# First cross attention of a decoder kernel: values kept on chip, maxima over two banks, score units of 512 columns

## The chip, the cores and the metric

The kernel runs on one core of a Trainium2 chip. The metric is the device time of one execution in microseconds; the time before is the median of three runs. The engines are named as the profile names them: PE (TensorE, matmuls; PEld its weight loads), DVE (VectorE), ACT (ScalarE), POOL (GpSimd) and SP (SyncE, which issues all the DMAs here).

## The reference, cut to what matters

A decoder of two layers for a batch of 4 sequences of 256 rows and 128 channels, with a context of 1601 rows of 64 channels a sequence. The second part of the first layer adds a causal self attention and a cross attention over the context, both with 16 heads of 8 channels. The change touches the cross attention.

```
scale = np.float32(1.0 / np.sqrt(D))                  # D = 8, H = 16, B = 4
...
qc = _heads(x @ Wcq + bcq)                            # (4, 16, 256, 8)
kc = _heads(cross_input @ Wck + bck)                  # (4, 16, 1601, 8)
vc = _heads(cross_input @ Wcv + bcv)
attc = jnp.einsum('bhqd,bhkd->bhqk', qc, kc) * scale
y = y + jnp.einsum('bhqk,bhkd->bhqd', jax.nn.softmax(attc, axis=-1), vc)
y = y.transpose(0, 2, 1, 3).reshape(x.shape[0], T, C)
return y @ Wp + bp
```

## The kernel before

The program is a row of stages; each stage is one or more blocks in which every engine has its own list of instructions, and at a block's end all engines meet. Semaphores order the engines inside a block. For the part in question the stages are, in this order: `stage_project` (`p1`: queries, keys and values of both attentions), `stage_context` (`c0`: keys and values of the context), `stage_attention` as `a1` (causal self attention), `stage_attention` as `ac` (cross attention), `stage_output`.

**Projections.** Each product is split into three bf16 parts whose sum is the fp32 value (names `p_full`, `p_rest`, `p_part`). SP stores the parts in DRAM, six copies in the order in which the bf16 products need them: 3 DMAs for each half of a unit (class `Scratch`, L340), 12 for the cross attention's queries `qc`, then 8 for the values of the self attention (L379).

**Context stage.** 16 units of keys (4 sequences, 4 pieces of about 400 rows) and 52 tiles of values. A key unit goes PE (L2005), ACT (first part, L2028), DVE (rest, L2042), ACT (second part, L2032), POOL (third part, L2065), SP (3 DMAs, six copies to `kc`, L340); the second ACT instruction of a unit stands behind the first one of the unit two later (`LAG = 2`), and the buffers are rings of four (`RING = 4`). A value tile goes PE (L2013), DVE (L2057, into the tile `c_vt`, 32 columns for each head of which 8 are values and the rest ones), SP (one DMA of 256 KB to `vc`, L379).

**Cross attention.** 16 steps, each for one sequence and four heads. For each step SP loads the queries twice (`ac_qz`, with two zero rows, for the maxima, and `ac_qb`, whose two extra rows take the shift), the keys `ac_kb` (with two rows of ones beside the shift rows) and the values `ac_vs`. Two heads lie on PE's rows 0 to 49 and 64 to 113, so that products of both can run side by side. PE makes scores for the row maxima, 32 slots of 401 columns a step (L652), each in one of two banks; DVE takes the maximum of each (L805) and, after 32, the maximum of four pieces (L811), its negative in two bf16 parts (L816, L818). PE turns these into rows (L670), ACT copies them into the queries (L865). Then PE makes the transposed scores, 13 groups of up to 1024 columns over two pairs of banks (L688), ACT their exponential (L877), PE weighs the values with them (L720; the ones in the values' tile give the denominators), ACT copies out (L884), PE spreads the denominators (L738), DVE inverts them (L830), POOL multiplies (L921).

The maxima slots of step s + 2 stand between the groups of step s, some ahead of the scores and some behind; the function `step` of the PE block lists them, and a loop with four steps in its body runs it. All of this stage's PE work stands in one list, so a slot that waits for DVE holds up the scores behind it.

## Time and profile before

| | us |
|---|---|
| median of 3 runs (2418.25 to 2421.07) | 2418.93 |
| span of the profiled execution | 2410.9 |
| projections `p1`, from 177 to 216 | 39 |
| context stage, from 216 to 303 | 87 |
| self attention, from 303 to 405.4 | 102.4 |
| cross attention, from 405.4 to 828 | 422.6 |

The profiled execution's own time is its span, 2410.9 us, and what lies around it; the median lies 8.0 us above the span. Over the whole span PE is busy 76%, DVE 52%, ACT 39%, POOL 21%. The limits differ from stage to stage, so each stage is read by itself: a row of the windows view gives, for one stretch, the busy time of every engine with its number of instructions, the clock that PE was granted (1.00 is 2.4 GHz and 0.50 is 1.2 GHz, and a mean lies between when both occur), and how busy the 16 DMA engines were. "PE busy" is the union of overlapping matmuls whose ends are modelled, so it says more of when PE had work than of how much it could still take.

### The profile page before, as it was taken

The numbers are of one execution on the slowest core, as the hardware profiler recorded it, in microseconds if no ns is written. First come the engines' busy times: TensorE is split into PE (matmuls) and PEld (weight loads), VectorE is DVE, ScalarE is ACT, GpSimd is POOL, SyncE is SP. The second block draws the span as 40 slices with busy tenths as digits, with TensorE's granted clock in tenths as the row PEclk, the third lists the DMA queues.
The fourth block names the chain that finished last, engine by engine and source line by source line (L and its number), as shares of the span: only waits on it lengthen the run. The fifth ranks groups of instructions, "written<-read, shape, count | busy, mean of one in ns | idle before, by whom it ended". The sixth has DMA issues, their size and how long they took to land. (4 is left out here: it accounts for less than half of the span.)

```text
span 2410.9 us, 44614 instructions
## 1 busy us (share of the span) xinstructions
PE 1836.2 (76%) x16613; PEld 997.2 (41%) x16613; DVE 1245.8 (52%) x2710; ACT 940.5 (39%) x1346; POOL 512.0 (21%) x360
## 2 busy tenths in 40 slices
PE   2764376888888826998899589436888888897498
PEld 1542243233233423654356456312444444444365
DVE  2663267887788233335844357353555555551322
ACT  1432143266566522221155235221455555554133
POOL 2112112000000000002644100102554445543100
PEclk8885578688889857998999779765999999999699
DMA  8417922132322021100000000022221122110010
GB/s 230 109 40 204 291 56 68 47 82 59 77 56 68 15 93 39 35 30 0 1 1 2 1 1 2 18 65 48 49 46 40 38 49 47 40 33 1 18 35 26
DMA packets 172337, 130.36 MB, mean 54 GB/s; under 512 B 22212, under 2 KB 156556, under 8 KB 171660
## 3 DMA queue, kind: packets, MB, share of 16 engines
q1 hardware_dynamic: 172172, 128.07, 19.8%
q8 instruction: 114, 1.87, 0.3%
q14 instruction: 51, 0.42, 0.1%
HBM read 67.56 MB, written 40.78 MB: 45 GB/s over the span
## 5 line engine op out<-in xcount | busy, mean ns | idle before, releaser
L1842 DVE TENSOR_REDUCE ta_mxp<-ps 128x1 f32<-128x401 f32 x512 | 264.4, 569 | 267.0 <-PE ps L1757 264.2
L805 DVE TENSOR_REDUCE ac_mxp<-ps 128x1 f32<-128x401 f32 x512 | 273.1, 567 | 44.4 <-PE ps L652 38.3
L877 ACT ACTIVATE ac_prob<-ps 128x1024 f32<-128x1024 f32 (+1 forms) x208 | 210.2, 1023 | 106.9 <-PE ps L688 105.2
L1865 ACT ACTIVATE ta_prob<-ps 128x2048 f32<-128x2048 f32 (+1 forms) x112 | 196.5, 1755 | 121.8 <-PE ps L1797 121.8
L652 PE MATMUL ps<-ac_kb,ac_qz 50*128 50x401 bf16 x512 | 181.0, 380 | 39.5 <-DVE ac_mxp L805 15.1
L720 PE MATMUL ps<-ac_prob,ac_vs 128*32 128x256 f32 (+1 forms) x1664 | 146.9, 426 | 3.6 <-ACT ac_prob L877 3.5
L1793 PE MATMUL ps<-qxf,ta_k 32*128 32x256 f32 (+1 forms) x1664 | 134.7, 407 | 12.8 <-ACT ta_shiftT L1883 9.2
L1757 PE MATMUL ps<-ta_kb,ta_qb 96*128 96x401 bf16 x512 | 130.9, 356 | 13.3 <-DMA ta_kb<-ta_kh 12.6
L652 PEld LDWEIGHTS ps<-ac_kb,ac_qz 50*128 50x128 bf16 x512 | 48.5, 95 | 199.9 <-DVE ac_mxp L805 168.7
L2307 PE MATMUL ps<-xT,e_wi 128*128 128x512 f32 x256 | 117.2, 613 | 14.5 <-DMA e_wd<-in_e_down 11.0
L1929 POOL TENSOR_TENSOR yT<-ta_prob 128x1024 f32<-128x1024 f32 x40 | 94.1, 2351 | 141.6 <-ACT ta_prob L1865 117.4
L688 PE MATMUL ps<-ac_qb,ac_kb 50*128 50x256 bf16 (+1 forms) x832 | 118.2, 292 | 5.4 <-issue 4.1
L2317 PEld LDWEIGHTS ps<-e_wd,e_hid 128*128 128x128 f32 x1024 | 116.9, 192 | 7.6 <-issue 7.6
L1813 PE MATMUL ps<-ta_prob,ta_vs 128*32 128x256 f32 (+1 forms) x1664 | 117.5, 390 | 0.0
L2317 PE MATMUL ps<-e_wd,e_hid 128*128 128x128 f32 x1024 | 116.9, 275 | 0.0
L1929 POOL TENSOR_TENSOR z<-ta_prob 128x1024 f32<-128x1024 f32 x40 | 94.1, 2353 | 107.1 <-ACT ta_prob L1865 87.4
L2364 DVE SCALAR_TENSOR_TENSOR x<-ps,weight,x 128x128 f32<-128x128 f32 x128 | 36.0, 344 | 135.3 <-PE ps L2317 135.3
L921 POOL TENSOR_TENSOR oc<-ac_sums 128x256 f32 (+1 forms) x16 | 11.6, 724 | 401.0 <-DVE ac_sums L830 401.0
L1793 PEld LDWEIGHTS ps<-qxf,ta_k 32*128 32x128 f32 (+1 forms) x1664 | 66.3, 184 | 59.9 <-issue 36.9
L2356 DVE TENSOR_TENSOR e_hid<-e_gate,ps 128x512 f32<-128x512 f32 x64 | 43.7, 687 | 84.2 <-ACT e_gate L2333 84.2
L1067 POOL TENSOR_TENSOR turned<-turned,fenc 128x512 f32<-128x512 f32 x32 | 40.1, 1263 | 216.9 <-DVE turned L1054 216.8
L656 PE MATMUL ps<-a_kb,a_qb 96*128 96x128 bf16 (+1 forms) x256 | 48.0, 263 | 45.0 <-DMA a_kb<-k 44.0
(322 smaller groups left out, 3488.0 us busy)
## 6 DMA issues: line engine op xcount, KB each, us to landing
ta_kb<-ta_kh SPq DMA_DIRECT2D x128, 100.1 KB, 2.2
vc<-c_vt SPq DMA_DIRECT2D x48, 256.0 KB
ac_vs<-vc SPq DMA_DIRECT2D x16, 768.0 KB
ac_kb<-kc SPq DMA_DIRECT2D x32, 200.1 KB, 3.3
ta_kb<-ta_kl SPq DMA_DIRECT2D x64, 100.1 KB, 2.2
v<-p_vt SPq DMA_DIRECT2D x16, 256.0 KB
a_vs<-v SPq DMA_DIRECT2D x32, 128.0 KB
e_wi<-in_e_in SPq DMA_DIRECT2D x8, 512.0 KB, 3.5
```

Source lines behind the costliest of these rows:

```text
L652: ins = pe.matmul(o, qz[at:at + KR, buf, gg, qt * P:(qt + 1) * P], kb[at:at + KR, buf, 0, gg, k0:k0 + n], start=True, stop=True)
L688: ins = pe.matmul(o, kb[at:at + KR, buf, 0, gg, kt * P:kt * P + rows], qb[at:at + KR, buf, 0, gg, :], start=True, stop=True)
L720: ins = pe.matmul(o[:, q0:N], w, pr, start=(kt == 0 and not ones), stop=last, skip_group_check=True)
L805: v.tensor_reduce(o, i, AX.X, ALU.max).then_inc(scores_read.s, 1)
L877: a.activation(prob[0:rows, ring, 0:n], banks[0:rows, 0:n], ACT.Exp, scale=scale).then_inc(exp_done.s, 1)
L1757: pe.matmul(bank[:, 0:401], qb[:, s % 2, g, qt * P:(qt + 1) * P], kb[:, s % 2, g, c * 400:c * 400 + 401], start=True, stop=True).then_inc( ...
L1793: pe.matmul(k.ps[0:rows, 2 + g, (t % 2) * N:(t % 2 + 1) * N], k32[r, s % 4, t * P:t * P + rows], q[r, part(s), cols], start=True, stop=False)
L1813: ins = pe.matmul(o, w, prob[0:rows, n % 3, g, (t % 2) * N:(t % 2 + 1) * N], start=(t == 0 and not ones), stop=(t == KT_CTX - 1), skip_gro ...
L1842: v.tensor_reduce(mxp[:, qt * G + g, c:c + 1], k.ps[:, turns.bank(slot), 0:401], AX.X, ALU.max).then_inc(scores_read.s, 1)
L1865: a.activation(prob[0:rows, n % 3, :, 0:w], k.ps[0:rows, 2:6, 0:w], ACT.Exp, scale=scale).then_inc(exp_done.s, 1)
L1929: g_.tensor_tensor(both[m % 2].rearrange("p (g n) -> p g n", g=G), prob[:, n % 3, :, 0:N], prob[:, n % 3, :, N:2 * N], ALU.add).then_inc(a ...
L2317: ins = pe.matmul(k.ps[:, 4 + c, t * P:(t + 1) * P], hid[:, f, (c * 4 + t) * P:(c * 4 + t + 1) * P], wd[:, par, f * C:(f + 1) * C], start= ...
```

## The change

The self attention `a1` now stands ahead of the context stage. `stage_context` is replaced by `stage_first_context`: the values stay on chip, in `vflat` (9 columns a head, the ninth a one), four tiles to a DVE instruction; keys are stored once in three parts (`kd`, 3 DMAs a unit). `stage_attention` as `ac` is replaced by `stage_first_cross`, written out without loops. A step makes the maxima of a pair of heads at once, two scores in two banks and one DVE maximum over both (16 a step); DVE transposes the negative maxima (`ac_negm` to `ac_negT`) and SP copies them with 8 DMAs into two rows of the queries, of which there is now one copy a step. The transposed scores come in 26 units of 512 columns over three banks, each with both its matmuls on the same row half; the exponentials go to a ring of 12 places in the memory of the transposed context (`cT`). Two steps share one bank of results; ACT copies it out, PE spreads the denominators with `spread8`, ACT inverts by Ln and Exp, POOL multiplies. `MAX_LEAD = 8`: maxima stand 24 ahead of the first unit and are then spread evenly, 16 over 26 units. The queries `qc` are stored with 6 DMAs for each half of a unit (class `Stacked`), and the setup fills one more constant matrix.

```diff
+class Stacked:
+
+    def __init__(self, nc, name):
+        self.D = 8
+        self.ap = nc.dram_tensor(name, (BH, 6, 8, N), BF16, kind="Internal").ap()
+        self.stores = 6
+
+    def store(self, sp, sem, row0, tile, col0, width):
+
+        b = row0 // P
+        for slot, part in enumerate((0, 0, 0, 1, 1, 2)):
+            sp.dma_start(self.ap[b * H:(b + 1) * H, slot, :, :], tile[:, part, :]).then_inc(sem.s, 16)
...
-def stage_context(nc, k, name, wk, wv, kbias, vbias, scratch, vals, cT, pitch):
-
...
+VPITCH = 9
+FIRST_UNITS = 26
+DEN_AT = 9
+MAX_LEAD = 8
+def stage_first_context(nc, k, name, wk, wv, kbias, vbias, kd, vflat, kflat, cT):
+
+    keys = [(b, c) for b in range(B) for c in range(4)]
...
+                g.memset(v5[:, :, :, :, 8].rearrange("p b t h -> p (b t h)"), 1.0).then_inc(filled.s, 1)
+                g.memset(vflat[:, B * KT_CTX * H * VPITCH:], 0.0).then_inc(filled.s, 1)
...
+                g.memset(kflat[96:128, :].bitcast(F32), ONES).then_inc(filled.s, 1)
...
+                for n in range(NK):
+                    b, c = keys[n]
+                    t0, w = CHUNKS[c]
...
+                    pe.matmul(k.ps[:, n % 4, 0:w], wk[0:CC, :], cT[0:CC, b * T_CTX + t0:b * T_CTX + t0 + w],
+                              start=True, stop=True).then_inc(kmm.s, 1)
...
+                    for t in range(q, min(q + 4, KT_CTX)):
+                        m = rows_of(t)
+                        ins = pe.matmul(k.ps[0:m, 4 + n % 4, (t - q) * P:(t - q + 1) * P],
+                                        cT[CC:P, b * T_CTX + t * P:b * T_CTX + t * P + m], wv[CC:P, :],
+                                        start=True, stop=True)
+                    ins.then_inc(vmm.s, 1)
...
+                    v.tensor_tensor(v5[0:m, b, q:q + nt, :, 0:8],
+                                    k.ps[0:m, 4 + n % 4, 0:nt * P].rearrange("p (t h d) -> p t h d", t=nt, d=8),
+                                    vbias[0:m, :].rearrange("p (h d) -> p h d", d=8).unsqueeze(1).broadcast_to(
+                                        [m, nt, H, 8]), ALU.add).then_inc(read.s, 1)
...
+                for n, (b, c) in enumerate(keys):
+                    t0, w = CHUNKS[c]
+                    sp.wait_ge(pool.s, pool.at(n + 1))
+                    for p in range(3):
+                        sp.dma_start(kd[b * H:(b + 1) * H, p, :, t0:t0 + w],
+                                     part[:, n % RING, p, 0:w]).then_inc(wrote[n % RING].s, 16)
...
+def stage_first_cross(nc, k, name, scale, qd, kd, vflat, kb, spare, out):
+
+    NS, G, NU, NB, NP, PAIRS = B * 4, 4, FIRST_UNITS, 4, 12, B * 4 // 2
+    NM = 16 * NS
...
+                def load(s):
+                    buf, h0 = s % NB, s // 4 * H + s % 4 * G
+                    if s >= NB:
+                        sp.wait_ge(st_ready.s, st_ready.at(turn(s - NB, NU - 1) + 1))
+                    for half in range(2):
+                        at, h = 64 * half, h0 + half
+                        sp.dma_start(qb[at:at + 48, buf, :, :],
+                                     qd[h:h + 3:2].rearrange("g a d t -> (a d) g t")).then_inc(ops[buf].s, 16)
+                        for r0, parts in ((0, 3), (24, 2), (40, 1)):
+                            sp.dma_start(kb[at + r0:at + r0 + 8 * parts, buf, :, :],
+                                         kd[h:h + 3:2, 0:parts].rearrange("g a d t -> (a d) g t")).then_inc(
+                                             ops[buf].s, 16)
+
+                def shift(s):
+                    sp.wait_ge(negmax.s, negmax.at(s + 1))
+                    for half in range(2):
+                        to = qb[64 * half + 48:64 * half + 50, s % NB, :, :].rearrange(
+                            "h g (q i r) -> h (g q) i r", q=2, i=4)
+                        for i in range(4):
+                            sp.dma_start(to[:, :, i, :], negT[32 * i + 8 * half:32 * i + 8 * half + 8, s % 2, :]).then_inc(
+                                landed[s % 2].s, 16)
+
+                for s in range(3):
+                    load(s)
+                for s in range(NS):
+                    shift(s)
+                    if s + 3 < NS:
+                        load(s + 3)
...
+                def maxima(m):
+                    s, j = divmod(m, 16)
+                    gg, qt, c = j // 8, j // 4 % 2, j % 4
+                    if j == 0:
+                        pe.wait_ge(ops[s % NB].s, ops[s % NB].at(128 * (s // NB + 1)))
+                    if m > 1:
+                        pe.wait_ge(scores_read.s, scores_read.at(m - 1))
+                    for half in range(2):
+                        r = slice(64 * half, 64 * half + 48)
+                        ins = pe.matmul(k.ps[:, 2 * (m % 2) + half, 0:401], qb[r, s % NB, gg, qt * P:(qt + 1) * P],
+                                        kb[r, s % NB, gg, c * 400:c * 400 + 401], start=True, stop=True)
+                    ins.then_inc(scores.s, 1)
+                def transposed_scores(s, u):
+                    n = turn(s, u)
+                    if n > 2:
+                        pe.wait_ge(exp_done.s, exp_done.at(n - 2))
+                    if u == 0:
+                        pe.wait_ge(landed[s % 2].s, landed[s % 2].at(128 * (s // 2 + 1)))
+                    bank = k.ps[:, 4 + n % 3, :]
+                    if u < 24:
+                        p, g = divmod(u, G)
+                        r = slice(64 * (g % 2), 64 * (g % 2) + 50)
+                        for t in range(2):
+                            t0 = (2 * p + t) * P
+                            ins = pe.matmul(bank[:, t * N:(t + 1) * N], kb[r, s % NB, g // 2, t0:t0 + P],
+                                            qb[r, s % NB, g // 2, :], start=True, stop=True)
...
+                def weigh(s, p):
+                    b, h0 = s // 4, s % 4 * G
+                    pe.wait_ge(exp_done.s, exp_done.at(turn(s, 4 * p + 3 if p < 6 else NU - 1) + 1))
...
+                    for t in (2 * p, 2 * p + 1) if p < 6 else (12,):
+                        rows = P if p < 6 else TAIL
+                        for g in range(G):
+                            a0 = ((b * KT_CTX + t) * H + h0 + g) * VPITCH
+                            u, cols = (4 * p + g, t % 2 * N) if p < 6 else (24 + g % 2, g // 2 * N)
+                            ins = pe.matmul(k.ps[32 * g:32 * g + 32, 7, c0:c0 + N], vflat[0:rows, a0:a0 + 32],
+                                            prob[0:rows, slot(s, u), cols:cols + N], start=(t == 0), stop=(t == 12),
+                                            skip_group_check=True)
...
+                    pe.wait_ge(out_read.s, out_read.at(d + 1))
+                    pe.matmul(k.ps[:, 4 + n % 3, :], k.spread8[:, :], sums[:, d % 2, :],
+                              start=True, stop=True).then_inc(st_ready.s, 1)
...
+                done = 16 + MAX_LEAD
+                for m in range(done):
+                    maxima(m)
+                for s in range(NS):
+                    for u in range(NU):
+                        if s > 1 and s % 2 == 0 and u == DEN_AT:
+                            denominators(s // 2 - 1)
+                        transposed_scores(s, u)
+                        due = min(NM, 16 + MAX_LEAD + (s * NU + u + 1) * 16 // NU)
+                        for m in range(done, due):
+                            maxima(m)
+                        done = due
+                        if s > 0 and u == 0:
+                            weigh(s - 1, 5)
+                        if s > 0 and u == 2:
+                            weigh(s - 1, 6)
+                        if u == 8:
+                            weigh(s, 0)
+                        if u in (10, 14, 18, 22):
+                            weigh(s, (u - 6) // 4)
+                weigh(NS - 1, 5)
+                weigh(NS - 1, 6)
+                denominators(PAIRS - 1)
...
+                    v.tensor_reduce(mxp[:, :, j // 4, j % 4], k.ps[:, 2 * (m % 2):2 * (m % 2) + 2, 0:401], AX.X,
+                                    ALU.max).then_inc(scores_read.s, 1)
+                    if j < 15:
+                        continue
...
+                    v.tensor_reduce(mx[:, :, :], mxp[:, :, :, :], AX.X, ALU.max).then_inc(vec.s, 1)
...
+                    v.transpose(negT[:, s % 2, :], negm[:, s % 2, :]).then_inc(negmax.s, 1)
...
+                    a.activation(prob[0:rows, slot(s, u), :], k.ps[0:rows, 4 + n % 3, :], ACT.Exp,
+                                 scale=scale).then_inc(exp_done.s, 1)
...
+                    a.activation(sums[:, d % 2, :], k.ps[:, 7, :], ACT.Copy).then_inc(out_read.s, 1)
...
+                    a.activation(lg[:, d % 2, :], k.ps[:, 4 + n % 3, :], ACT.Ln).then_inc(exp_done.s, 1)
...
+                    a.activation(inv[:, d % 2, :], lg[:, d % 2, :], ACT.Exp, scale=-1.0).then_inc(inverted.s, 1)
...
-                qc, kc = Scratch(nc, "qc", 8, N, "q"), Scratch(nc, "kc", 8, T_CTX, "k")
-                v1, vc = Values(nc, "v1", 8, N), Values(nc, "vc", 8, T_CTX)
+                qc = Stacked(nc, "qc")
+                kd = nc.dram_tensor("kd", (BH, 3, 8, T_CTX), BF16, kind="Internal").ap()
+                v1 = Values(nc, "v1", 8, N)
...
                 stage_project(nc, k, "p1", heads, (k.xT, sub(w0, W0, "xv"), row("xv"), v1))
+                stage_attention(nc, k, "a1", N, 8 ** -0.5, "causal", q1, k1, v1, o1)
+                vflat = sb_in(c2, "vflat", [P, B * KT_CTX * H * VPITCH + 32])
+                kflat = sb_in(c2, "kflat", [P, 4 * 2 * T_CTX], BF16)
                 stage_end_load(nc, k, "got_ctx", 2)
-                stage_context(nc, k, "c0", sub(wc0, WC0, "ck"), sub(wc0, WC0, "cv"), col("xck"),
-                              row("xcv"), kc, vc, cT0, T_CTX)
-                stage_attention(nc, k, "a1", N, 8 ** -0.5, "causal", q1, k1, v1, o1)
-                stage_attention(nc, k, "ac", T_CTX, 8 ** -0.5, None, qc, kc, vc, oc)
+                stage_first_context(nc, k, "c0", sub(wc0, WC0, "ck"), sub(wc0, WC0, "cv"), col("xck"),
+                                    row("xcv"), kd, vflat, kflat, cT0)
+                stage_first_cross(nc, k, "ac", 8 ** -0.5, qc.ap, kd, vflat,
+                                  kflat[:, :].rearrange("p (n g t) -> p n g t", n=4, g=2), cT0[:, :], oc)
...
```

On PE, in the cross attention, before, from the middle of a step (rows of REGISTER_ALU compute a semaphore's number in the loop):

```order
L652 MATMUL ps<-ac_kb,ac_qz 128x401
L688 MATMUL ps<-ac_qb,ac_kb 128x256 x4
L640 REGISTER_ALU
L652 MATMUL ps<-ac_kb,ac_qz 128x401
L703 REGISTER_ALU
L720 MATMUL ps<-ac_prob,ac_vs 32x256 x4
L640 REGISTER_ALU
L652 MATMUL ps<-ac_kb,ac_qz 128x401
L688 MATMUL ps<-ac_qb,ac_kb 128x256 x4
```

and now, from the first step (`kflat` holds the keys, `cT` the exponentials, `vflat` the values):

```order
L2203 MATMUL ps<-kflat,ac_qb 128x401 x2
L2219 MATMUL ps<-ac_qb,kflat 128x256 x4
L2203 MATMUL ps<-kflat,ac_qb 128x401 x2
L2239 MATMUL ps<-cT,vflat 32x256 x8
L2219 MATMUL ps<-ac_qb,kflat 128x256 x2
L2203 MATMUL ps<-kflat,ac_qb 128x401 x2
L2219 MATMUL ps<-ac_qb,kflat 128x256 x2
L2239 MATMUL ps<-cT,vflat 32x256 x8
```

Maxima scores come in pairs, score units in twos or singly between them, and the weighing of two key tiles in one piece.

On DVE, in the same stage, before (the first slots of a step):

```order
L805 TENSOR_REDUCE ac_mxp<-ps 128x1
L791 REGISTER_ALU
L794 COPY ac_sums<-ps 128x256
L791 REGISTER_ALU
L805 TENSOR_REDUCE ac_mxp<-ps 128x1
L830 RECIPROCAL ac_sums<-ac_sums 128x64
L791 REGISTER_ALU
L805 TENSOR_REDUCE ac_mxp<-ps 128x1
L830 RECIPROCAL ac_sums<-ac_sums 128x64
```

and now, a whole step:

```order
L2280 TENSOR_REDUCE ac_mxp<-ps 128x2 x16
L2285 TENSOR_REDUCE ac_mx<-ac_mxp 128x8
L2288 TENSOR_SCALAR ac_negm<-ac_mx 128x2x4
L2290 SCALAR_TENSOR_TENSOR ac_negm<-ac_mx,ac_negm 128x2x4
L2295 STREAM_TRANSPOSE ac_negT<-ac_negm 128x32
```

The copies and reciprocals have left DVE, and the transposition stands behind the sixteen maxima.

On SP, now, the end of the context stage's stores and the loads of the cross attention, with the first shift behind three steps' loads (before, each value tile's store stood between the key stores):

```order
L2096 DMA kd<-c_part 16x8x400 x9
L2028 UNCONDITIONAL_BRANCH
L2161 UNCONDITIONAL_BRANCH
L2169 DMA ac_qb<-qc 48x2x256
L2172 DMA kflat<-kd 24x2x1601
L2172 DMA kflat<-kd 16x2x1601
L2172 DMA kflat<-kd 8x2x1601
```

A step's load is eight DMAs in place of the twelve for queries and keys and two for values.

## Rows read from the trace of the kernel before

**Rows 1.** Windows: stretch, busy us and instructions of each engine, PE clock, DMA share, GB/s

```profile
177.00:216.00 39.00, 10.38 (x28) 5.82 (x28) 12.25 (x22) 7.34 (x12) 8.44 (x6) 0.59 0.62 175
216.00:303.00 87.00, 38.21 (x136) 25.15 (x136) 25.14 (x69) 16.43 (x32) 14.65 (x17) 0.50 0.90 264
...
405.40:828.00 422.60, 359.90 (x3174) 119.17 (x3174) 320.15 (x644) 233.79 (x256) 21.09 (x20) 0.84 0.26 63
...
457.20:795.00 337.80, 298.64 (x2806) 104.04 (x2810) 271.67 (x558) 208.51 (x229) 9.41 (x13) 0.89 0.26 64
```

**Rows 2.** Waits, 200 to 306 us: who for whom, us, times, longest

```profile
ACT c_part L2028 <- DMA kc<-c_part: 46.7, 12, 5.0
DVE c_vt L2057 <- DMA vc<-c_vt: 46.5, 32, 3.7
```

**Rows 3.** Timeline, cross attention: start, us, engine, line, tiles, count

```profile
781.50 1.02 ACT L877 ACTIVATE ac_prob<-ps 128x1024 f32<-128x1024 f32 x1 [0.48 <-PE ps L688]
782.93 1.02 ACT L877 ACTIVATE ac_prob<-ps 128x1024 f32<-128x1024 f32 x1 [0.40 <-PE ps L688]
...
796.49 0.39 PE L688 MATMUL ps<-ac_qb,ac_kb 50*128 50x256 bf16 x4
...
796.87 0.64 PE L720 MATMUL ps<-ac_prob,ac_vs 128*32 128x256 f32 x8
...
797.44 0.39 PE L688 MATMUL ps<-ac_qb,ac_kb 50*128 50x256 bf16 x4
```

**Rows 4.** Groups by line and shape, cross attention: busy us, mean ns, idle before

```profile
L805 DVE TENSOR_REDUCE ac_mxp<-ps 128x1 f32<-128x401 f32 x512 | 273.1, 567 | 44.4 <-PE ps L652 38.3 <-DVE ac_negm L818 0.9
L877 ACT ACTIVATE ac_prob<-ps 128x1024 f32<-128x1024 f32 x192 | 194.0, 1023 | 100.0 <-PE ps L688 98.5
...
L830 DVE RECIPROCAL ac_sums<-ac_sums 128x64 f32<-128x64 f32 x64 | 33.3, 532 | 0.1
...
L811 DVE TENSOR_REDUCE ac_mx<-ac_mxp 128x8 f32<-128x32 f32 x16 | 3.0, 186 | 0.5
```

**Rows 5.** Timeline of SP's queue in the projections

```profile
199.66 6.22 SPq L340 DMA_DIRECT2D qc<-p_part  x12
```

**Rows 6.** Groups by line and shape, start of the cross attention, POOL

```profile
L902 POOL MEMSET ac_kb<- 2x6404 f32 x1 | 5.4, 5429 | 0.0
```

**Rows 7.** Groups by line and shape, context stage

```profile
L2065 POOL TENSOR_TENSOR c_part<-c_rest,c_part 128x400 bf16<-128x400 f32 x12 | 11.1, 928 | 35.9 <-ACT c_part L2032 35.9
...
L2028 ACT ACTIVATE c_part<-ps,col 128x400 bf16<-128x400 f32 x12 | 7.1, 596 | 38.5 <-DMA kc<-c_part 34.7 <-PE ps L2005 3.8
...
L2032 ACT ACTIVATE c_part<-c_rest 128x400 bf16<-128x400 f32 x12 | 6.2, 528 | 0.6 <-DVE c_rest L2042 0.6
```

**Rows 8.** DMA issues, 120 to 306 us: count, KB each, median us to landing

```profile
kc<-c_part SPq DMA_DIRECT2D x12, 100.0 KB, 4.0
...
q<-p_part SPq DMA_DIRECT2D x4, 64.0 KB, 1.8
```

**Rows 9.** Tile `ac_kb`: duration ns least, median, most; first and last start

```profile
L688 PE MATMUL ps<-ac_qb,ac_kb x832: 266/270/418, 457.2 to 821.5; 50*128 50x256 bf16 x154, 50*65 50x256 bf16 x13
...
L652 PE MATMUL ps<-ac_kb,ac_qz x512: 327/342/539, 415.4 to 790.0; 50*128 50x401 bf16 x171
```

**Rows 10.** Groups by line and shape, 300 to 900 us, 512 columns

```profile
L805 DVE TENSOR_REDUCE a_mx<-ps 128x2 f32<-128x512 f32 x32 | 21.9, 691 | 5.4 <-PE ps L659 2.9
...
L805 DVE TENSOR_REDUCE a_mx<-ps 128x4 f32<-128x512 f32 x16 | 10.3, 644 | 8.8 <-PE ps L659 8.7
...
L877 ACT ACTIVATE a_prob<-ps 128x512 f32<-128x512 f32 x16 | 9.6, 598 | 1.2 <-PE ps L696 0.7
```

**Rows 11.** Windows around a step's edge, and in the second layer's cross attention

```profile
502.00:504.00 2.00, 0.97 (x14) 0.23 (x6) 1.63 (x5) 1.46 (x3) 0.00 (x0) 1.00 0.07 21
...
506.00:508.00 2.00, 2.00 (x15) 0.58 (x14) 1.59 (x4) 0.84 (x1) 0.00 (x0) 0.50 0.97 211
...
1700.00:1800.00 100.00, 87.69 (x1200) 45.08 (x1192) 53.30 (x104) 50.90 (x58) 53.63 (x25) 1.00 0.21 50
```

251 lines of the change are left out of this document (157 added, 94 removed), and 1 row of the table SECOND_HOME.

## The prediction

> **What bounds the kernel now.** I first read the stretches of the span [rows 1], to see which part of the program the change touches and what it costs. The change rewrites two stages of the first decoder layer: the context stage (216 to 303 us, 87 us) and the first cross attention (405.4 to 828 us, 422.6 us), and it touches the end of the projections ahead of them (177 to 216 us). These stages run one after another, nothing of the rest of the program lies beside them, so a microsecond saved there is a microsecond of the span.
>
> The context stage is bound by its stores. DMA share is 0.90 at 264 GB/s while no engine is half busy [rows 1], and the waits name them: ACT waits 46.7 us for keys to be stored, DVE 46.5 us for values [rows 2].
>
> In the cross attention, 457 to 795 us is the steady part. PE is busy 298.6 of 337.8 us, DVE 271.7, ACT 208.5 [rows 1]. None is at 100%: they take turns. One key group (1024 columns of exponentials, 13 of them in a step, 16 steps) has a pitch of about 1.43 us at full clock: exponentials start at 781.50 and 782.93 [rows 3], though one lasts only 1.02. The groups by line [rows 4] show what DVE does meanwhile: 512 maxima of 567 ns and 64 reciprocals of 532 ns, all on the engine whose answer lets PE write its next score bank.
>
> **The projections and the setup.** The queries of the cross attention were stored with 12 DMA issues, taking 6.22 us of SP [rows 5]; now they take 24. Twelve more at 0.52 us are 6.2 us, and SP is the queue that ends this stage. Bounds: 0, if the DMA engines, busy in that stretch (share 0.62 on average, [rows 1]), catch up while SP is slower, and 6.2. I take 5, nearer to the row. Six more small POOL instructions at the start: 0.5.
>
> **The context stage.** Gone: 52 value stores, the padded 256 KB ones among them, and half of the key bytes (three parts, not six). Moved into it: the filling of two row blocks of ones. A POOL memset of 6404 words took 5.43 us [rows 6], and three smaller ones on the value tile come to 1.4 us at the same rate or a little faster; with the block's edges 7.5 us. Then 16 key units. The unit's chain is two ACT conversions, 0.60 and 0.53 us, a POOL subtraction of 0.93 [rows 7], three SP issues of 0.52 and a landing. The ring has four places and the second conversion of a unit stands on ACT behind the first of the unit two later, so two units cost one full chain: 0.60 + 0.53 + 0.93 + 1.56 + landing + 0.3 for the hops. The landing is 1.8 us for a 64 KB store of the projections and 4.0 us for a 100 KB key store in the saturated stage [rows 8]. With 300 KB each 2.9 us the engines are far from saturated, so I take 2.0. The pair then costs 5.9 us. The first four units start freely, the fifth at about 7.3 us, the fifteenth five pairs later at 36.8, the last one ends its chain at 44; with edges 47. The stage comes to 54.5 us against 87: **-32.5**. Bounds: with the landing of 4.0 a pair costs 7.9 and the stage about 68 (-19); with 1.8 and cheaper issues of 0.4 about 48 (-39).
>
> **The cross attention, engine by engine, for 1024 columns.** PE first. A matmul of 401 columns lasts 342 ns and one of 256 columns 270 ns at their medians [rows 9], so streaming costs 0.5 ns a column, 0.19 and 0.12 us. Two matmuls on different row halves stream side by side: four of them end after 0.39 us, one pair later than the 0.27 of one [rows 3, 9]. Weighing takes 0.57 us (from 796.87 until the next scores start at 797.44, [rows 3]). Before: four transposed scores in two pairs 0.24, 2.46 maxima scores 0.47, weighing 0.57: 1.28. Now a score unit has both its matmuls on the same row half, so they stream one after the other: two units 0.48; 1.23 pairs of maxima scores 0.23; weighing 0.57: 1.28 again. PE gains nothing.
>
> DVE: a maximum over two banks reads 802 columns. Bounds: twice 567 ns [rows 4], 1.13 us, above; from 401 columns in 567 ns to 512 in 644 or 691 [rows 10] the slope is 0.7 to 1.1 ns a column, so 0.85 to 1.01 by extension. I take 0.96. That is 1.23 x 0.96 = 1.18 for 1024 columns; per step four small operations of about 0.2 us (186 ns is the nearest, [rows 4]; the transposition of 32 columns is not in the trace, I put it there), another 0.07 per group. The reciprocals and copies are gone, to a Ln and an Exp on ACT. DVE falls to 1.25.
>
> ACT: two exponentials of 512 columns cost 2 x 598 = 1.20 us [rows 10] where one of 1024 cost 1.02 [rows 4]; per step 26 x 0.60 = 15.6 us, with its share of the results, Ln and Exp 16.5. The Trainium skill ("Perfetto Trace Analysis", Optimizing Scalar/DVE Operations) speaks against this cut: every ScalarE operation carries a fixed access overhead, and grouping into larger ones pays on a saturated engine. By the rows that overhead is 2 x 598 - 1023 = 173 ns, 13 more of them a step, 36 us over 16 steps, and by that rule alone the time would be 2334; but the rows put the step above ACT's 16.5 us, so the sum leaves it out.
>
> So a group's pitch lies between 1.25 to 1.28 (DVE, PE) and the 1.43 that the same PE load takes now. Against the old pitch speaks that maxima now have half as many handshakes, each bank pair with 0.96 us of DVE work to hide PE's answer. I take 1.37, a little above the middle: 17.8 us a step. Once per two steps a 512-column spreading matmul takes a turn (1.14 us, from twice the 0.57 of 256 columns): 0.6. **Step: 18.4 us.**
>
> The new shift wait. PE waits at a step's first unit for eight small DMAs, and behind it on PE stand all maxima scores, so DVE too would run dry. The last maxima score of the next step stands behind unit 12, 13 units (13 x 0.71 = 9.2 us) before that wait. Its chain: two maxima 1.9, four small operations 0.8, eight issues at 0.37 to 0.52 (3.0 to 4.2), a landing of 1.8 [rows 8]: 7.5 to 8.7. Covered; with a landing of 4.0 it would show 1.7 us at most, some of it hidden by three filled banks.
>
> Sum of the stage: loads ahead of the first score 9 (eight issues of 0.52, 4.0 landing, an edge), 24 maxima before the first exponential 23, fifteen steps 276, the last without maxima 16, tail (results, spreading, Ln, Exp, division) 4.5: 328.5 against 422.6: **-94**.
>
> The profiled execution has a span of 2410.9 us, 8.0 below the median of 2418.93. 2410.9 - 94 - 32.5 + 5 + 0.5 = 2290, and with the same 8 outside **2298 us**.
>
> **Rivals.**
> (A) The clock falls as often as now. After the gap at a step's edge (PE busy 0.97 of 2 us) the granted clock goes from 1.00 to 0.50, that is from 2.4 to 1.2 GHz, for some 10 us [rows 11]; the mean in the steady part is 0.89, so 22% of the time is at the lower level. There a group costs PE 2.56 us, a step 33.3. With the same share a step takes 1/(0.78/18.4 + 0.22/33.3) = 20.4 us, +32: 2330; with twice the share 22.9, 2370. For it: a wait at each step's edge stays. Against it: the old edge held a chain of PE, ACT and PE again that the new one has as DMAs under cover, and the second layer's cross attention, also written out without loops, keeps 1.00 with PE 88% busy [rows 11]. The Trainium skill ("TensorE: Matmul & The Clock Gate", HAM oscillation — how this bites in real kernels) states that recurring waits for data make the clock fall in every tile; by that rule the time is this rival's.
> (B) The pairs of maxima scores do not stream side by side. PE pays 0.19 more per pair, 3 us a step; the pitch is PE's 1.51 and the step some 20.4: 2330. Against it the four scores in 0.39 us.
> (C) DVE alone sets the pace and PE and ACT never hold it up: 16 x 0.96 + 0.84 = 16.2 us a step, -33: 2265.
> (D) Slower: PE at 1.2 GHz through the whole cross attention, because every 512-column unit leaves it a small gap. A step of 33.3 us gives 565 us for the stage and 2534 in all. It decides against the kernel from a step of 26.0 us on, which is a share of 65% at the lower level, a mean clock under 0.68. Against it: now, with the same load and larger gaps, it is 0.89.
>
> **How the numbers follow.** Forecast 0.55, A 0.20, B 0.06, C 0.12, D 0.04; the remaining 0.03 is split between sums that fall between (faster 0.01) and within 0.2% of the old time (0.02), about the least that a measurement of this kernel can tell from no change. Faster is 0.94, same 0.02, slower 0.04. The range goes down to C with some of the context stage's better bound (2255) and up to A's first half and the worse landing together (2350).
>
> **What would show it.** Context stage at 50 to 60 us with DMA share well under half; two-bank maxima at 0.9 to 1.0 us, 256 of them; exponentials near 600 ns; 16 steps of 18 to 19 us; clock at least 0.9 there. The pitch is the weakest step: if a step takes over 20 us, look whether PE's clock, the wait for the landed shift or the maxima's wait for PE makes the difference. The forecast is wrong if a maximum costs over 1.1 us, if the shift's DMAs land later than 4 us, or if the clock stays below 0.8.

## The result, and the profile after

The changed kernel takes 2308.69 us (median of 4 runs, 2306.41 to 2320.62), 0.9564 of the time before (95% interval 0.9531 to 0.9597, of which the ratio given is the middle; the two medians stand at 0.954). The forecast was 2298 with a range of 2255 to 2350.

The windows view of the kernel after, by stage (columns as in [rows 1]): projections, self attention, context stage, cross attention, the rest.

```profile
179.47:226.00 46.53, 10.04 (x28) 5.67 (x28) 12.47 (x21) 7.35 (x12) 8.44 (x6) 0.57 0.53 147
226.00:329.15 103.15, 76.61 (x934) 50.83 (x934) 76.67 (x166) 48.95 (x80) 19.12 (x19) 0.88 0.21 52
329.15:387.58 58.43, 24.71 (x136) 21.37 (x136) 23.40 (x33) 16.31 (x32) 22.22 (x20) 0.56 0.32 85
387.58:722.43 334.85, 283.67 (x3024) 118.64 (x3025) 250.37 (x320) 228.72 (x441) 10.49 (x9) 0.91 0.19 36
722.43:2305.40 1582.97, 1249.48 (x11295) 725.63 (x11295) 715.96 (x1592) 573.15 (x866) 420.17 (x253) 0.88 0.11 29
```

With the same edges in the kernel before (the first and last instruction of each stage) the account is:

| stage | before | after | difference | forecast |
|---|---|---|---|---|
| up to the projections | 177.8 | 179.5 | +1.7 | +0.5 |
| projections | 38.3 | 46.5 | +8.2 | +5 |
| self attention | 102.7 | 103.2 | +0.5 | 0 |
| context stage | 86.9 | 58.4 | -28.5 | -32.5 |
| cross attention | 422.6 | 334.9 | -87.7 | -94 |
| the rest | 1582.6 | 1583.0 | +0.4 | 0 |
| span | 2410.9 | 2305.4 | -105.5 | -121 |

The whole gain lies in the two rewritten stages. No run puts the old context stage back, so the cause of its gain is read from the waits and the DMA share alone (0.90 before, 0.32 after). Where they stand now, by the groups view of the cross attention after (answers to [rows 4]):

```profile
L2280 DVE TENSOR_REDUCE ac_mxp<-ps 128x2 f32<-128x802 f32 x256 | 239.7, 986 | 60.4 <-PE ps L2203 58.6
L2306 ACT ACTIVATE cT<-ps 128x512 f32<-128x512 f32 x384 | 201.3, 605 | 90.3 <-PE ps L2219 77.4 <-PE ps L2224 12.8
L2203 PE MATMUL ps<-kflat,ac_qb 48*128 48x401 bf16 x512 | 111.8, 360 | 52.7 <-DMA kflat<-kd 27.8 <-DVE ac_mxp L2280 24.0
```

and by the waits view of the context stage after (answer to [rows 2]; the wait of VectorE for stores is gone with the stores):

```profile
ACT c_part L2056 <- DMA kd<-c_part: 22.7, 12, 3.6
```

The cross attention has 32.8 us before its first exponential, sixteen steps in 296.5 us, and a tail of 5.6 us. A step's length is read here from the starts of its first exponential and the next step's; where the timeline merges a row of them, they are spaced evenly. Steps that ran at the full clock take 17.5 us, and 18.8 where the denominators are spread; five meet a fall of the clock (1.1 to 1.6 us each, as far as they can be compared) and the first begins at the lower level. Before, an undisturbed step took 22.4. One such step of each kernel, first of before and then of after, in the windows view:

```profile
480.47:502.82 22.35, 19.47 (x201) 6.84 (x198) 19.39 (x41) 14.63 (x17) 0.72 (x1) 1.00 0.28 75
```
```profile
438.79:456.33 17.54, 15.91 (x195) 7.16 (x190) 15.69 (x21) 13.45 (x27) 0.00 (x0) 1.00 0.21 42
456.33:475.13 18.80, 17.24 (x197) 7.39 (x193) 15.68 (x21) 14.93 (x30) 1.30 (x1) 1.00 0.20 40
```

The second row of after is a step with the denominators, which stand in every step of before. Against the mean of the two, PE's busy time fell by 2.9 us, its idle time by 1.3 (2.88 before, 1.63 and 1.56 after), DVE's busy time by 3.7; ACT's hardly moved (0.4). The window of before and the first one of after follow for single lines of PE (columns: stretch, PE busy, PEld busy, clock, DMA share, GB/s): maxima scores, transposed scores and weighing, first before (L652, L688, L720), then after (L2203, L2219, L2239).

```profile
480.47:502.82 22.35, 10.16 (x33) 2.97 (x32) 1.00 0.28 75
480.47:502.82 22.35, 7.12 (x54) 2.73 (x52) 1.00 0.28 75
480.47:502.82 22.35, 8.31 (x104) 2.08 (x104) 1.00 0.28 75
```
```profile
438.79:456.33 17.54, 6.48 (x32) 2.19 (x32) 1.00 0.21 42
438.79:456.33 17.54, 7.46 (x48) 2.96 (x48) 1.00 0.21 42
438.79:456.33 17.54, 7.08 (x111) 2.69 (x106) 1.00 0.21 42
```

The maxima scores occupy PE for 10.16 us of a step before and 6.48 after; the weighing, now two key tiles in one piece, falls from 8.31 to 7.08. The maxima scores are the row on which the cross attention's gain turns, and the forecast had PE gaining nothing in all.

### The profile page after: what moved, and what is told of

The parts are those of the page before. It is cut to its first block and busy times, and to the rows that moved or that the text cites. A ratio compares the mean times of both kernels' runs of the same rounds, so it can differ in the third digit from the quotient of the medians.

```text
span 2305.4 us, 42707 instructions
## 1 busy us (share of the span) xinstructions
PE 1750.2 (76%) x16463; PEld 993.8 (43%) x16463; DVE 1174.0 (51%) x2350; ACT 935.6 (41%) x1531; POOL 509.7 (22%) x358
## 3 DMA queue, kind: packets, MB, share of 16 engines
q1 hardware_dynamic: 110504, 95.40, 16.1%
## 5 line engine op out<-in xcount | busy, mean ns | idle before, releaser
L2280 DVE TENSOR_REDUCE ac_mxp<-ps 128x2 f32<-128x802 f32 x256 | 239.7, 986 | 60.4 <-PE ps L2203 58.6
L2306 ACT ACTIVATE cT<-ps 128x512 f32<-128x512 f32 (+1 forms) x416 | 215.1, 604 | 90.3 <-PE ps L2219 77.4
L2203 PE MATMUL ps<-kflat,ac_qb 48*128 48x401 bf16 x512 | 111.8, 360 | 52.7 <-DMA kflat<-kd 27.8
L2219 PE MATMUL ps<-ac_qb,kflat 50*128 50x256 bf16 x768 | 124.0, 281 | 12.2 <-ACT cT L2306 4.9
L2239 PE MATMUL ps<-cT,vflat 128*32 128x256 f32 (+1 forms) x1664 | 119.3, 403 | 0.5 <-ACT cT L2306 0.5
L2219 PEld LDWEIGHTS ps<-ac_qb,kflat 50*128 50x128 bf16 x768 | 46.7, 96 | 95.3 <-ACT cT L2306 71.5
L2336 POOL TENSOR_TENSOR oc<-ac_sums,ac_inv 128x512 f32<-128x512 f32 x8 | 10.3, 1292 | 324.0 <-ACT ac_inv L2320 324.0
```

Of the source, the lines that this page charges most:

```text
L2219: ins = pe.matmul(bank[:, t * N:(t + 1) * N], kb[r, s % NB, g // 2, t0:t0 + P], qb[r, s % NB, g // 2, :], start=True, stop=True)
L2239: ins = pe.matmul(k.ps[32 * g:32 * g + 32, 7, c0:c0 + N], vflat[0:rows, a0:a0 + 32], prob[0:rows, slot(s, u), cols:cols + N], start=(t == ...
L2280: v.tensor_reduce(mxp[:, :, j // 4, j % 4], k.ps[:, 2 * (m % 2):2 * (m % 2) + 2, 0:401], AX.X, ALU.max).then_inc(scores_read.s, 1)
L2306: a.activation(prob[0:rows, slot(s, u), :], k.ps[0:rows, 4 + n % 3, :], ACT.Exp, scale=scale).then_inc(exp_done.s, 1)
```

## The experiments

The time of each kernel and its steps; "step" is an undisturbed one without and with the denominators, "clock" the mean granted clock of the sixteen steps.

| kernel | us | step | clock |
|---|---|---|---|
| before | 2418.9 | 22.4 | 0.89 |
| after | 2308.7 | 17.5 / 18.8 | 0.95 |
| one_bank_maxima | 2318.2 | 17.9 / 19.0 | 0.93 |
| unpaired_maxima | 2388.2 | 21.4 / 22.4 | 0.86 |
| narrow_maxima | 2272.2 | 16.1 / 17.9 | 0.98 |
| division_on_dve | 2320.5 | 18.9 / 19.2 | 0.94 |
| both_undone | 2428.0 | none undisturbed | 0.78 |
| before_no_division | 2392.7 | 21.1 | 0.91 |
| before_constant_shift | 2425.7 | 22.0 | 0.80 |
| lead_2 | 2441.3 | 25.2 / 29.5 (with waits) | 0.77 |
| half_exponentials | 2301.2 | 17.4 / 18.5 | 0.95 |
| half_weighing | 2324.4 | 16.6 (clock 0.89) / 17.4 | 0.71 |
| weigh_split | 2302.2 | 17.3 / 18.9 | 0.94 |
| combined | 2274.1 | 17.5 / 19.0 | 0.94 |

Of the experiments, all but combined are single runs, so the steps, not the totals, carry small differences; the kernel before took 2409 to 2424 us beside them. The clocks of before_no_division and before_constant_shift are those of 457 to 795 us.

**What the pairing of the maxima is worth.** One bank at a time, on DVE alone:

```diff
-v.tensor_reduce(mxp[:, :, j // 4, j % 4], k.ps[:, 2 * (m % 2):2 * (m % 2) + 2, 0:401], AX.X, ALU.max)
+for half in range(2):
+    v.tensor_reduce(mxp[:, half, j // 4, j % 4:j % 4 + 1], k.ps[:, 2 * (m % 2) + half, 0:401], AX.X, ALU.max)
```

> The changed kernel (2308.7 us) with one part undone: each pair of maxima scores is read by two maxima of 401 columns, one bank each, in place of one of 802. Theory 1, VectorE's list sets the step: it did so before (32 maxima of 567 ns, four reciprocals and a copy are 21.2 of a step of 22.4 us at full clock) and does so now (16 of 986 ns and four small ones 16.5 of 18.2 us). Undone, it holds 32 x 0.567 + 0.8 = 18.9 us, the step becomes about 20.5 and the start 3.6 us longer: about 2349. Theory 2, TensorE's one list sets the step and VectorE follows it: the step only rises to VectorE's 18.9, about 2324. Theory 3, the gain came from the step's edge, where a chain of TensorE, ScalarE and TensorE was taken out: the steps stay, the start alone is longer, about 2312.

The step grew by 0.3 us, less than theories 1 and 2 said. The timeline of DVE tells why: two wide maxima in a row of after take 1.89 us, and four narrow ones in a row here 2.02 (first after, then this kernel).

```profile
470.93 1.89 DVE L2280 TENSOR_REDUCE ac_mxp<-ps 128x2 f32<-128x802 f32 x2 [0.35 <-PE ps L2203]
```
```profile
471.14 2.02 DVE L2281 TENSOR_REDUCE ac_mxp<-ps 128x1 f32<-128x401 f32 x4 [0.44 <-PE ps L2203]
```

Neighbours overlap in the trace, so a mean of 567 ns counts the overlap twice; in a row one takes 0.505 us, and the wide one saves 0.07 us a pair, not the 0.17 of the forecast. Then the pairing undone on both engines, as in the kernel before:

```diff
-for half in range(2):
-    ins = pe.matmul(k.ps[:, 2 * (m % 2) + half, 0:401], ...)
+ins = pe.matmul(k.ps[:, m % 2, 0:401], ...)        # 32 a step, each with its own wait
```

> The changed kernel with the pairing of the maxima undone on both engines: 32 single maxima scores a step over two banks, each with its own maximum of 401 columns and its own waits, as before; the units, the shift by DMA and the division stay as changed. Undoing the wide maximum on VectorE alone cost only 0.3 us a step, so what is undone further here is that two scores of a pair stream side by side on TensorE and wait once. Theory 8, that is where the pitch came from: 16 more scores at 0.19 us and 16 more waits a step, 3 to 4 us: steps of 20.5 to 22, 2350 to 2370. Theory 3, the regular pitch has little to do with it: steps under 19, 2318 to 2325.

2388.2, 80 us back, more than any theory said. The windows view of this kernel: an undisturbed step without and one with the denominators, and (PE's columns alone) the maxima scores, L2202, in the second.

```profile
647.62:669.00 21.38, 18.87 (x188) 7.69 (x188) 17.24 (x37) 14.09 (x26) 0.00 (x0) 1.00 0.20 35
568.74:591.18 22.44, 20.31 (x190) 8.11 (x190) 17.24 (x37) 15.44 (x29) 1.29 (x1) 1.00 0.18 34
```
```profile
568.74:591.18 22.44, 9.73 (x32) 2.73 (x32) 1.00 0.18 34
```

These steps are 3.6 to 3.9 us longer than those of after, as theory 8 had it, and the second is as long as a step of before. Over sixteen steps that makes some 60 us (an estimate from these rows); the sixteen steps grew by 82.7, and the rest went with a clock of 0.86 in place of 0.95. So side-by-side scores with one wait for two are what the pairing brings. The run undoes three things at once (streaming side by side, half the waits, four banks in place of two), and no run parts them. The rows give an indication: in the step with the denominators PE's busy time grew by 3.1 us, of which the maxima scores make 2.8 (6.91 in after, 9.73 here), and its idle time by 0.6. So most of it is the scores' own time on PE, and the waits show less. Last, DVE's part made nearly free:

```diff
-k.ps[:, 2 * (m % 2):2 * (m % 2) + 2, 0:401]
+k.ps[:, 2 * (m % 2):2 * (m % 2) + 2, 0:128]
```

> The changed kernel with the maxima taken over 128 of the 401 columns of each bank; the rest of each row is left out of the maximum, everything else is there. By the slope of 0.7 to 1.1 ns a column a maximum then lasts 0.4 to 0.6 us. Theory 1, VectorE sets the step: with its list at about 9 us a step the next one is TensorE, busy 16.5 us of a step, so a step of about 17 us and a start 10 us shorter: about 2280. Theory 2, TensorE's list with its waits sets it: the step stays within 0.3 us of 18.2, and only the start is shorter: 2295 to 2300.

As theory 1 had it, a step takes 17.0 us on the mean (16.1 and 17.9). The total is lower than its 2280 because the clock stayed at 1.00 in nearly all steps:

```profile
432.58:448.66 16.08, 15.36 (x194) 7.20 (x190) 7.09 (x20) 13.44 (x27) 0.00 (x0) 1.00 0.25 46
```

PE is busy 96% here. Its list of 15.4 us is the floor of this step, and in the changed kernel the waits for DVE (15.7 us of work of its own) put another 0.9 to 1.5 us on it. Neither engine alone sets the step; they take turns.

**What the division was worth.** In the kernel before, three of four reciprocals are left out and the last cut to a column; in the changed kernel, ScalarE's Ln and Exp give way to a copy and eight reciprocals on DVE.

```diff
 if name == "ac":
+    if piece < PIECES - 1: return
+    d_ = d_[:, 0:1]
 ins = v.reciprocal(d_, d_)
```

> The kernel before with the inversion of the denominators left out in the cross attention: of each step's four reciprocals of 64 columns one of a single column is left, so the results aren't divided rightly; all else is as it was. The runs so far speak against VectorE alone as the bound (undoing the two-bank maxima cost 0.3 us a step, not 2.3). Theory 3, the step's edge is what the change took out: a step of 22.4 us holds 13 regular pitches of 1.46 and some 3.4 us of extra gaps, which lie where reciprocals, the copy of the denominators and the shift's chain stand. The reciprocals stand between maxima for which TensorE waits (0.54 us before the scores at 487.14), so without them a step loses 1.5 to 2 us: 24 to 32 us in all, about 2388. Theory 5, the reciprocals fill time in which VectorE would wait anyway: under 0.5 us a step, 2407 or more.

```diff
-a.activation(lg[:, d % 2, :], k.ps[:, 4 + n % 3, :], ACT.Ln)
-a.activation(inv[:, d % 2, :], lg[:, d % 2, :], ACT.Exp, scale=-1.0)
+a.activation(lg[:, d % 2, :], k.ps[:, 4 + n % 3, :], ACT.Copy)
+ins = v.reciprocal(inv[:, d % 2, c], lg[:, d % 2, c])     # 8 times, between maxima
```

> The changed kernel with the division undone: ScalarE copies the spread denominators (0.6 us, as its Ln did), and VectorE makes eight reciprocals of 64 columns for each two steps between the maxima, as before in number and place. Leaving the reciprocals out of the kernel before took its undisturbed step from 22.35 to 21.1 us. Theory 3, they cost the same here: eight in an even step, 2.5 us for two steps, 20 in all: 2325 to 2332. Theory 6, they fill idle time of VectorE (busy 16.1 of 18 us): under 5 us in all, 2314 at most.

Without reciprocals the old step is 21.1 us, 1.2 us shorter; with them the new one grows by 0.4 with the denominators and 1.3 without, 0.9 on the mean. In totals +12 us in the changed kernel, between the two theories, and 2392.7 against the median of 2418.9 before. Both undone together:

> Both of these undone together: single maxima and reciprocals on VectorE. Theory 8 with 3: both take VectorE's and TensorE's alternation and add up, 4.5 to 5 us a step: 2375 to 2390, so that the cross attention has lost nearly all of its gain. Theory 9, the rest (units of 512 columns over three banks, the shift by DMA, results copied once for two steps) holds most of the gain: 2345 or less.

2428.0, no faster than before: the cross attention has lost all it gained, and more. Single parts came to 80 and 12 us; together 119. Part of that is the clock, at 0.78 in the windows view of its sixteen steps:

```profile
428.16:835.60 407.44, 365.15 (x2964) 134.64 (x2964) 274.79 (x581) 231.55 (x430) 9.04 (x7) 0.78 0.12 23
```

So theory 9 falls: the finer units, the shift by DMA and the single copy of results bring no gain here without the pairing and the division on ACT.

**The shift's wait.** In the kernel before, the matmuls of the shift take a constant matrix and no longer wait for the maxima:

```diff
-pe.wait_ge(negmax.s, (s + 1) + negmax.base)
-... negm[:, buf % 2, qt * G + g, :]
+... k.identb[:, 0:NSH]
```

> The kernel before with the shift rows of the cross attention made from a constant matrix: TensorE does not wait for the negative maxima, its eight small matmuls and ScalarE's two copies stay, and the maxima are made as before but have no part in the result. Theory 3: the wait at the edge goes (TensorE waited 1.08 us for VectorE at 481.7, ahead of the copies and the first scores), 1.1 to 1.5 us a step, and some of the fall of the clock behind the edge with it: 2385 to 2397. Theory 5, the wait for the maxima's last answer only moves to the next maxima scores: within 5 us of before.

2425.7, no gain. An undisturbed step is 0.3 us shorter, but the clock fell more often, to 0.80 where it had been 0.89, so this wait at the step's edge was not what cost the old kernel its time, and theory 3 falls for it. Then, in the changed kernel, a shorter lead:

```diff
-MAX_LEAD = 8
+MAX_LEAD = 2
```

> The changed kernel with maxima 18 ahead of the first unit in place of 24 (MAX_LEAD 2 for 8), so the last maximum of a step stands behind unit 22, three units ahead of the wait for the landed shift, in place of 13. Theory 3, the shift's chain is as long as predicted and hidden only by the lead: two maxima, four small operations, eight issues of 0.65 and a landing of 2 are 9 to 10 us, three units cover 2, so 7 to 8 us a step show, on 15 steps: 2410 to 2430, about as slow as before. Theory 6, the other engines catch up during the wait (TensorE, VectorE and ScalarE each have 1.2 to 4 us of idle time a step): half of it shows, about 2365.

2441.3. The waits view of its steps names the wait, fifteen times and nearly seven microseconds each:

```profile
DVE ac_mxp L2280 <- PE ps L2203: 176.3, 79, 7.9
...
PE ps L2219 <- DMA ac_qb<-ac_negT: 101.4, 15, 7.1
```

With the 2 us that three units cover, the chain is about as long as the forecast's 7.5 to 8.7 us, though its eight issues take 5.35 us (row 381.11 below, from another run), not 3.0 to 4.2. The other 31 us of the loss went with a clock of 0.77, and the lead of 24 maxima is what makes the new shift harmless: in the changed kernel the same wait totals 2.1 us.

**ScalarE, and TensorE's load.**

```diff
-a.activation(prob[0:rows, slot(s, u), :], k.ps[0:rows, 4 + n % 3, :], ACT.Exp, ...)
+a.activation(prob[0:rows, slot(s, u), 0:256], k.ps[0:rows, 4 + n % 3, 0:256], ACT.Exp, ...)
```

> The changed kernel with exponentials of only the first 256 of the 512 columns of each unit; the weighing reads these twice, so half of the exponentials is left out and TensorE and VectorE have the same work. ScalarE's load falls from about 15 to about 10 us a step. Theories 1 and 2: ScalarE is not the bound, its wait for scores grows instead; the step falls by less than 0.5 us, 2300 to 2309. Theory 4, the finer cut of the exponentials is what holds the step (26 of 597 ns in place of 13 of 1023): the step falls by 2 us or more, 2275 or less.

A step lost 0.1 to 0.3 us although ACT's work fell by 5 us a step: ACT is not the bound, and theory 4 falls.

```diff
-for t in (2 * p, 2 * p + 1) if p < 6 else (12,):
+for t in (2 * p,) if p < 6 else (12,):
```

> The changed kernel without the weighing of the odd key tiles: six of the thirteen tiles of each step are left out, some 3.2 us of TensorE work a step at 0.535 us a tile. Theory 1, VectorE sets the step: it stays above VectorE's own 16.5 us, at 17.3 to 17.8, about 2298. Theory 2, TensorE sets it: the step falls by the whole 3.2 us until VectorE's 16.5 stops it, about 2280.

2324.4: with a fifth of PE's work in a step left out (3.2 of 15.9 us) the kernel became slower, which neither theory had. The windows view in steps of two microseconds shows a fall of the clock, behind a stretch in which PE was busy 1.07 of 2 us:

```profile
490.00:492.00 2.00, 1.73 (x22) 0.69 (x19) 1.86 (x6) 1.48 (x4) 0.00 (x0) 1.00 0.00 0
492.00:494.00 2.00, 1.07 (x14) 0.37 (x12) 2.00 (x4) 1.69 (x4) 0.00 (x0) 1.00 0.00 0
494.00:496.00 2.00, 1.82 (x22) 0.73 (x14) 2.00 (x3) 1.71 (x4) 0.00 (x0) 0.94 0.05 9
496.00:498.00 2.00, 2.00 (x16) 0.74 (x16) 1.57 (x2) 0.74 (x3) 0.00 (x0) 0.50 0.01 1
```

Over its sixteen steps the clock is 0.71, where the changed kernel has 0.95; most steps take 19 to 21 us. One step, with the denominators, ran at the full clock throughout:

```profile
618.25:635.65 17.40, 14.95 (x146) 5.66 (x149) 15.49 (x21) 15.15 (x30) 1.26 (x1) 1.00 0.22 43
```

It is 1.4 us shorter than its like in after (18.80). So the work left out is worth something at an equal clock, and what made the kernel slower is the clock. Why it falls so often here stays open.

**Two attempts to go on.** The weighing in pieces of one tile, two units apart:

```diff
-if u in (10, 14, 18, 22): weigh(s, (u - 6) // 4)
+if u >= 10 and u % 2 == 0 and u < 25: weigh(s, (u - 6) // 4, u // 2 % 2 == 0)
```

> The changed kernel with each weighing of two key tiles (1.07 us of TensorE in one piece, while ScalarE's three banks and VectorE's two pairs run dry) split in two pieces of one tile, set two units apart. Theory 2, TensorE's list is the bound and its pieces starve the others in turn: a step loses 0.4 to 1 us, 2293 to 2302. Theory 7, the order inside the list does not matter, only its sum: within 3 us of 2308.7. [...]

The steps did not change (17.3 and 18.9; sixteen of them 295.1 us against 296.5), so the order inside PE's list did not matter here, and the lower total of this single run is not shown to come from it. Then four edits together:

```diff
-for slot, part in enumerate((0, 0, 0, 1, 1, 2)):     # qc: 6 DMAs a half unit
+for slot, n, part in ((0, 3, 0), (3, 2, 1), (5, 1, 2)):
...
-rest, part: rings of 4; for p in range(3): sp.dma_start(kd[...], part[:, n % RING, p, 0:w])
+rest ring of 3, part ring of 8; sp.dma_start(kd[...], part[:, n % CR, :, 0:w])
...
-memsets of vflat and kflat in a block of their own
+memsets on POOL and DVE ahead of and behind their work on the units
```

> The changed kernel with four edits, each in a stage of its own: the queries stored with 3 DMAs a half unit in place of 6 (the projections: 46.5 us, of which 7.5 should go), the context stage with a ring of eight, one DMA of three parts a unit in place of three and the filling beside the work (58.4 us: the issues fall from 48 x 0.64 = 31 us to 16, ScalarE's 1.13 us a unit is next, so 30 to 36), the weighing split as in weigh_split (the first look at it lost 6 us), and, as the price of the new layouts, 16 loads a step in place of 8 (3 us at the start). Theory: 2308.7 - 7.5 - 25 + 3 - 6 = about 2273. Rival: the larger DMAs land later and the 16 loads stand ahead of the shift on SP's queue, so that TensorE waits for the shift 1 to 2 us a step: 2295 to 2310.

2274.14 us (median of 5, 2270.62 to 2284.46), 0.9417 of the time before (0.9392 to 0.9442): faster than both kernels, and next to the sum of 2273, though its parts were not as expected. The windows of its projections, context stage and cross attention:

```profile
176.51:213.96 37.45, 10.40 (x28) 5.82 (x28) 12.22 (x21) 7.35 (x12) 8.44 (x6) 0.59 0.65 182
```
```profile
317.18:347.80 30.62, 17.45 (x136) 15.14 (x136) 22.84 (x33) 15.83 (x33) 22.19 (x21) 0.72 0.70 161
347.80:693.10 345.30, 295.89 (x3024) 102.37 (x3024) 250.42 (x320) 240.40 (x441) 10.43 (x9) 0.89 0.12 35
```

The projections take 9.1 us less and the context stage 27.8 less, but the cross attention 10.4 more, where 3 more and 6 less were expected. Another 6.8 of the 33.1 us by which the span is shorter than that of after lie ahead of the projections (3.0) and behind the cross attention (3.8), where nothing was edited, so the nearness to the sum is in part luck. The timelines tell most of the 10.4: half a step's load on SP and the first scores on PE, first after, then here.

```profile
392.70 0.31 SPq L2169 DMA_DIRECT2D ac_qb<-qc  x1
393.05 1.15 SPq L2172 DMA_DIRECT2D kflat<-kd  x3
...
397.34 0.85 PE L2203 MATMUL ps<-kflat,ac_qb 48*128 48x401 bf16 x4 [27.79 <-DMA kflat<-kd]
```
```profile
355.00 1.56 SPq L2167 DMA_DIRECT2D ac_qb<-qc  x2
356.60 3.58 SPq L2170 DMA_DIRECT2D kflat<-kd  x6
...
363.89 0.85 PE L2200 MATMUL ps<-kflat,ac_qb 48*128 48x401 bf16 x4 [29.22 <-DMA kflat<-kd]
...
381.11 5.35 SPq L2179 DMA_DIRECT2D ac_qb<-ac_negT  x8
```

Twice as many issues, and each nearly twice as long: the first step's own loads hold back its first scores, which start 16.1 us into the stage in place of 9.8, and the first exponential comes after 40.3 us in place of 32.8. The other two steps' loads ahead of the first shift (381.11) cost little: DVE had its row ready at 379.8, 1.3 us earlier. The remaining 2.9 us are in the sixteen steps, where PE waits 7.8 us in all for the shift (1.6 in after), so the rival is seen too, at a smaller size.

## Why the prediction was right, and where its steps were not

The size and the sign were right, and so were the stages; in the cross attention the mechanism was only partly so. Step by step:

**Projections, +5, measured +8.2.** The term mis-sized is the issue: 24 take 15.36 us, 0.64 each, not the 0.52 of [rows 5]. That is 9.1 us more of SP, of which the stage shows 8.2.

```profile
201.22 15.36 SPq L383 DMA_DIRECT2D qc<-p_part  x24
```

The combined kernel with 12 issues has the stage back at 37.5. The 1.7 us ahead of the projections are not the POOL instructions of the setup (five, where the forecast counted six): combined has them too and starts its projections at 176.5, ahead of the kernel before.

**Context stage, -32.5, measured -28.5.** The block of fillings took 8.2 us (7.5 taken), the rest 50.3 (47). The chain was the right one: ACT waits for the stores of the unit four before (22.7 us, above). Its terms were short: an issue takes 0.60 us (0.52 taken), and a store lands after 2.3 (2.0 taken). In combined, with a ring of eight and one DMA a unit, which lands only after 5.9 us, ACT waits 3.1 us for stores, not 22.7; as both were changed together, the run does not tell which of them did it.

**Cross attention, -94, measured -87.7.** Start 32.8 us (32 forecast), tail 5.6 (4.5), steps 296.5 (292). An undisturbed step is 18.2 us on the mean (18.4), a wide maximum 986 ns (0.96), an exponential 605 (598); the wait for the shift is covered, as worked out, and lead_2 shows that it had to be. What the 292 leave out is the falls of the clock, some 8 us, which the shorter steps made good in part.

**The step that failed is PE's load, "PE gains nothing".** The forecast let both matmuls of a score unit stream one after the other and costed two units at 0.48 us, which ate up the 0.24 gained by the paired maxima. But two units that follow each other lie on different row halves, and PE ran them side by side. The timeline of after shows six matmuls of three units in 0.61 us and the two of a single unit in 0.39:

```profile
710.08 0.61 PE L2219 MATMUL ps<-ac_qb,kflat 50*128 50x256 bf16 x6
...
711.16 0.39 PE L2219 MATMUL ps<-ac_qb,kflat 50*128 50x256 bf16 x2 [0.47 <-ACT cT L2306]
```

One after the other, six would take 0.27 + 5 x 0.12 = 0.87. The Trainium skill ("TensorEngine Tiling (Array Packing)", Key Properties) says that different tiles of the array can run their loads and matmuls in parallel; these rows agree. So the units cost 1.1 us more a step (the rows by line, with 0.8 for the last tile), not 3, the maxima scores 3.7 less, not 3, and the weighing, which the forecast left as it was, 1.2 less.

That the time still came out is in part luck. With PE's load unchanged, the whole 4.0 us from a step of 22.4 to one of 18.4 had to come out of PE's idle time, and the forecast named half as many handshakes between DVE and PE for it. The rows show 2.9 us of busy time and 1.3 of idle time instead. Nor has its sum a term for the old step's edge: thirteen pitches of 1.43 are 18.6 of the old 22.4 us, and the new step leaves out the other 3.8, for which the forecast names causes (reciprocals, copies and the shift's chain leave the engines) but no sizes. The parts of that edge taken out of the old kernel gave 1.2 us (reciprocals) and 0.3 (the shift's wait); the rest is not shown part by part.

**The rivals.** A is in part what happened: the clock still falls, in five of sixteen steps, but each fall costs 1.1 to 1.6 us and the mean is 0.95, not 0.89. The Trainium skill ("TensorE: Matmul & The Clock Gate", HAM oscillation — how this bites in real kernels) tells of a loop that waits for DMA and whose clock falls in every tile; in after the clock does not fall in every step, while in half_weighing and both_undone its mean is below 1.00 in fifteen of the sixteen. B falls: the two scores of a pair end together after 0.34 us, as long as one alone takes (0.342, [rows 9]).

```profile
442.05 0.34 PE L2203 MATMUL ps<-kflat,ac_qb 48*128 48x401 bf16 x2 [0.19 <-DVE ac_mxp L2280]
```

C falls: a step takes 17.5 to 18.8 us, not 16.2, and in narrow_maxima PE alone holds it at 16.1. D stays away, though half_weighing at 0.71 and lead_2 at 0.77 show that it was no idle fear. The Trainium skill's grouping rule ("Perfetto Trace Analysis", Optimizing Scalar/DVE Operations), left out of the sum for want of a saturated ACT, stayed out rightly: half_exponentials gives back 0.1 to 0.3 us a step.

**The 8 us outside the span** were mostly two executions of the kernel before compared with each other. In each run of after the time is 1.8 us above its own span (2307.22 over 2305.4), and so it is in the runs of before that lie beside the experiments (2414.73 over 2412.9). The sum of spans was 15 us too low, the total only 11: the two errors covered each other in part.

## What to carry to other kernels

Where two engines answer each other in one list, look at what can run side by side for one answer, not only at each engine's own work: undoing the paired scores cost 80 us, most of a step's part of it PE's own time on them, and undoing the wider instruction alone about 10. A wait put into a list is as dear as its chain less its lead, so size the lead by the whole chain, issues included. And work taken off TensorE was no gain here while TensorE waited in turn with others, because its clock fell: look at the granted clock of the same stretch before counting such a gain.

## What was not expected of the hardware

- Leaving out six of thirteen tiles' weighing lowered the granted clock of the steps from 0.95 to 0.71 and made the kernel 16 us slower (one run; its sixteen steps took 15 us more); making VectorE's part cheaper raised it to 0.98 and saved 36.
- Maxima that follow each other on VectorE take 0.505 us each where their mean duration reads 565 ns; a product of mean and count overstates a full engine (18.1 us a step by the product, 16.2 by the spacing).
- A DMA issue on SP took 0.31 to 0.35 us at the median for a load of two heads at once (48 to 150 KB) and 0.61 to 0.76 for a load of one head (24 to 75 KB) from the re-laid tensor; the smaller transfer had the dearer issue. Size and layout changed together, so which of them makes it dearer is not shown.
